# Moving a pair's expansion in front of the next pair's absorbing product, with another PSUM bank

**Profile.** One profiled execution on the slowest core, in us unless ns is written; L12 is line 12 of the kernel. 1 busy time (PEld: TensorE's weight loads), 2 busy tenths in 40 slices (PEclk: granted clock), 3 DMA queues, 4 the chain that ended last, 5 costly groups with the idle time before them and its releaser, 6 DMA issues. The chain is left out here.

```text
span 2071.2 us, 31916 instructions
## 1 busy us (share of the span) xinstructions
PE 1985.0 (96%) x10048; PEld 1538.7 (74%) x10048; DVE 1498.6 (72%) x3213; ACT 1041.0 (50%) x2387; POOL 1532.1 (74%) x1308
## 2 busy tenths in 40 slices
PE   5999999999999999889999999999999999969998
PEld 5667676666676667579998999899998888853443
DVE  6897888888887777656666666666666666549997
ACT  3333222222222222266666666666666656538996
POOL 3446777777776565598888888888888888726786
PEclk8999999999999999999999999999999999989999
DMA  4211433434532311263312121212211221115776
GB/s 135 67 54 65 124 110 105 122 105 106 122 87 72 105 65 46 71 207 122 90 50 60 42 65 45 64 42 64 60 50 47 59 56 46 38 43 127 176 165 142
DMA packets 241656, 177.06 MB, mean 85 GB/s; under 512 B 185146, under 2 KB 212308, under 8 KB 240596
## 3 DMA queue, kind: packets, MB, share of 16 engines
q1 hardware_dynamic: 239380, 166.64, 29.6%
q0 software_dynamic: 2112, 8.39, 1.2%
HBM read 95.81 MB, written 56.63 MB: 74 GB/s over the span
## 5 line engine op out<-in xcount | busy, mean ns | idle before, releaser
L482 POOL TENSOR_TENSOR rope<-rope,rope_sin 128x448 f32<-128x448 f32 x384 | 447.8, 1182 | 296.2 <-DVE rope_sin L741 229.2
L1005 POOL TENSOR_SCALAR probs<-probs,r_sum 128x375 f32<-128x375 f32 x448 | 553.4, 1240 | 133.7 <-DVE r_sum L1177 133.4
L1171 DVE TENSOR_REDUCE neg_max<-bank 128x1 f32<-128x375 f32 x448 | 243.9, 545 | 255.7 <-PE bank L1047 251.1
L1131 ACT CAST pT<-bank 125x384 fp32r<-125x384 f32 x448 | 215.4, 481 | 220.7 <-PE bank L1054 218.0
L1181 DVE TENSOR_TENSOR pT<-bank,pT 125x384 fp32r<-125x384 f32 x448 | 247.0, 552 | 69.0 <-ACT pT L1131 68.7
L1123 ACT ACTIVATE probs<-bank,neg_max 128x375 f32<-128x375 f32 x448 | 260.3, 581 | 46.5 <-DVE neg_max L1171 43.6
L738 DVE TENSOR_TENSOR rope<-bank,cos_q_sb 128x448 f32<-128x448 f32 x384 | 236.2, 615 | 55.7 <-PE bank L490 55.5
L616 ACT CAST q_high<-bank 128x448 fp32r<-128x448 f32 x128 | 68.0, 531 | 322.6 <-PE bank L490 322.6
L1054 PE MATMUL bank<-ident,probs 128*125 128x128 f32 x1344 | 223.8, 276 | 5.9 <-DVE pT L1181 3.1
L1054 PEld LDWEIGHTS bank<-ident,probs 128*125 128x125 f32 x1344 | 208.4, 188 | 15.4 <-issue 10.2
L488 PE MATMUL bank<-xT,WqT 128*128 128x448 f32 x512 | 200.0, 391 | 13.5 <-DVE xT L684 7.0
(11 more groups left out here) (122 smaller groups left out, 4409.7 us busy)
## 6 DMA issues: line engine op xcount, KB each, us to landing
absorbed_scratch<-absorbed SPq DMA_DIRECT2D x128, 224.0 KB, 2.1
s_then_weights_then_keys<-absorbed_scratch SPq DMA_DIRECT2D x128, 224.0 KB, 3.2
s_then_weights_then_keys<-in_L_ffn_w SPq DMA_DIRECT2D x8, 1024.0 KB, 6.3
wvo_scratch<-wvo_parts SPq DMA_DIRECT2D x16, 512.0 KB, 3.1
Wvo<-wvo_scratch POOLq DMA_DIRECT2D x4, 2048.0 KB, 9.1
s_then_weights_then_keys<-in_x SPq DMA_DIRECT2D x32, 224.0 KB, 2.6
x_rows<-in_x SPq DMA_DIRECT2D x28, 256.0 KB, 4.2
x_scratch<-x_rows SPq DMA_DIRECT2D x28, 256.0 KB, 2.1
```

The source lines that it names most:

```text
L482: nc.gpsimd.tensor_tensor(rope[:, v % RS, j, :], rope[:, v % RS, j, :], rope_sin[:, j, :], ALU.add).then_inc(summed, 1)
L1005: nc.gpsimd.tensor_scalar(probs[:, m % PR, :], probs[:, m % PR, :], r_sum[:, 1, m % LAG:m % LAG + 1], None, ALU.mult).then_inc(scaled, 1)
L1131: nc.scalar.copy(pT[:, 0, :, tile_cols(m)], probs_out(m)).then_inc(p_high, 1)
L1171: nc.vector.tensor_reduce(neg_max[:, m % LAG:m % LAG + 1], score_in(m), AX.X, ALU.max, negate=True).then_inc(maxed, 1)
```

**Starting point.**

- time, median of 3 runs (lowest to highest): 2071.79 us (2070.78 to 2072.83)
- the profiled execution: time, span: 2073.05 us, 2071.2 us
- TensorE (PE) busy: 1985.0 us, 96% of the span
- VectorE (DVE) busy: 1498.6 us, 72%
- GpSimd (POOL) busy: 1532.1 us, 74%
- ScalarE (ACT) busy: 1041.0 us, 50%
- expansion (L506), first to last start: 68.5 to 867.9 us

**Task.**

```python
q_hk  = (layernorm(x) @ Wq.T).reshape(B, S, H, K)          # query product
q_big = einsum('bshk,hkq->bshq', q_hk, w_kc_q)             # enlarged to 384 columns
q_big = apply_rope(q_big, sin_q, cos_q)                    # rotated
q_r   = einsum('bshq,hqr->bhsr', q_big, W_qr)              # absorbed to 64 columns
k_r   = einsum('bld,hdr->bhlr', rope(ctx_512), W_kr)
scores = einsum('bhsr,bhlr->bhsl', q_r, k_r)
# the kernel multiplies q_r by W_kr first (the expansion), so that scores = (q_r W_kr) . rope(ctx)
x = x + tanh(g_xattn) * (softmax(scores) @ ... @ Wo.T)
x = x + tanh(g_ffn) * ffn(layernorm(x))                    # ternary weights, int8-like activations
```

**Patch.** In even iterations the expansion moves from between the query product and the enlargement to behind the enlargement, directly in front of the absorbing product of the next pair. Its first half goes to bank 6, the query product's, instead of bank 7; its second half stays in the spare bank 5. So it now also waits until `q_low` of unit u = 2n+6 has read bank 6, the next query product (odd u) waits until ScalarE has copied the first half out of bank 6, and the absorbing product waits for ScalarE's copy of bank 7 (`q_r`) instead of the copy of the first half. ScalarE's copies follow the new order. One use of the spare bank for x moves from the third place in an iteration to a fourth. The work itself is the same.

```diff
--- before.py
+++ after.py
@@ -220,12 +220,14 @@
             return None
         if k != 1:
             return ("x", g, k // 2 * 3) if pos == 1 else None
-        places = (1, 2) if u % 2 == 0 else (0, 1)
+        places = (1, 3) if u % 2 == 0 else (0, 1)
         return ("x", g, 1 + places.index(pos)) if pos in places else None
 
     def spare_use(u, pos):
 
-        if pos == 0 and u % 2 == 0 and 6 <= u <= NU + 4:
+        if pos == 2:
+            if u % 2 or not 6 <= u <= NU + 4:
+                return None
             return "e", u // 2 - 3, None
         if u < PAIRED:
             return row_use(u, pos)
@@ -238,7 +240,7 @@
 
     start_uses = [("x", 0, b) for b in range(GB)]
     order = {use: n for n, use in enumerate(
-        start_uses + [spare_use(u, pos) for u in range(NU + 5) for pos in range(3) if spare_use(u, pos)])}
+        start_uses + [spare_use(u, pos) for u in range(NU + 5) for pos in range(4) if spare_use(u, pos)])}
 
     def use_number(kind, n, part=None):
         return order[(kind, n, part)]
@@ -412,6 +414,7 @@
                 load_wq(HR + 1)
                 load_kc(HR + 1)
             after_use(u, 2)
+            after_use(u, 3)
             if u == PAIRED - 2:
                 load_w(0)
             if job is not None:
@@ -501,7 +504,8 @@
                     mm = nc.tensor.transpose(out[:, i * S:(i + 1) * S], rows[:, n % 2, part, i * P:(i + 1) * P], ident[0:S, 0:S])
             if kind == "e":
                 pe.wait_ge(q_r_ready, n + 1)
-                for e, to in ((0, bank[:, 7, 0:GT]), (1, out[:, 0:GT])):
+                pe.wait_ge(qT_ready, min(2 * n + 7, NU))
+                for e, to in ((0, bank[:, 6, 0:GT]), (1, out[:, 0:GT])):
                     h = units[2 * n + e][0]
                     mm = nc.tensor.matmul(to, Wr[e * R:(e + 1) * R, h % HR, 3 * R:], q_r[e * R:(e + 1) * R, :],
                                           start=True, stop=True, tile_position=(e * R, 0))
@@ -521,6 +525,8 @@
             pe.wait_ge(wq_done, h + 1)
             if v >= 1:
                 pe.wait_ge(qT_ready, v)
+            if v % 2 and v >= 7:
+                pe.wait_ge(eff_ready, (v - 1) // 2 - 2)
             for i in range(KT):
                 mm = three(bank[:, 6, 0:GT], WqT[:, h % HR, 0, i, :], WqT[:, h % HR, 1, i, :], xT[:, 0, i, g, :], xT[:, 1, i, g, :],
                            i == 0, i == KT - 1)
@@ -543,7 +549,7 @@
                 h = units[2 * p + e][0]
                 pe.wait_ge(r_got[h % HR], 16 * (h // HR + 1))
             if p >= 1:
-                pe.wait_ge(eff_ready, p)
+                pe.wait_ge(q_r_ready, p)
             for m, j in enumerate(ORDER):
                 pe.wait_ge(summed, (2 * p + 1) * 3 + (m + 1))
                 for e in range(2):
@@ -562,9 +568,10 @@
             if 1 <= u <= NU:
                 enlarge(u - 1)
             spare(u, 1)
+            spare(u, 2)
             if u % 2 == 0 and 4 <= u < NU + 4:
                 absorb(u // 2 - 2)
-            spare(u, 2)
+            spare(u, 3)
 
     @block.scalar
     def _(act):
@@ -587,7 +594,7 @@
             if kind == "e":
                 if n >= 1:
                     act.wait_ge(kept[0], 16 * n)
-                nc.scalar.copy(absorbed[:, 0, :], bank[:, 7, 0:GT]).then_inc(eff_ready, 1)
+                nc.scalar.copy(absorbed[:, 0, :], bank[:, 6, 0:GT]).then_inc(eff_ready, 1)
                 if n >= 1:
                     act.wait_ge(kept[1], 16 * n)
                 nc.scalar.copy(absorbed[:, 1, :], src[:, 0:GT]).then_inc(spare_read, 1)
@@ -618,16 +625,17 @@
             spare(u, 1)
             if u % HR == 1 and u // HR + 2 < NG:
                 root(u // HR + 2)
-            for pos in range(3):
+            for pos in range(4):
                 if u + 1 < PAIRED and row_use(u + 1, pos):
                     normalise(*row_use(u + 1, pos)[1:])
+            spare(u, 2)
             if u % 2 == 0 and 4 <= u < NU + 4:
                 p = u // 2 - 2
                 act.wait_ge(q_r_made, p + 1)
                 if p >= 1:
                     act.wait_ge(spare_filled, use_number("e", p - 1) + 1)
                 nc.scalar.copy(q_r[:, :], bank[:, 7, 0:GT]).then_inc(q_r_ready, 1)
-            spare(u, 2)
+            spare(u, 3)
             if u == PAIRED - 1:
                 act.wait_ge(table_in, 64)
                 nc.scalar.activation(gate_x[:, :], gate_x[:, :], ACT.Tanh)
```

**After the run.** The edit cost 2.5% of the run time.

The changed kernel takes 2121.78 us (median of 4 runs, 2120.41 to 2123.48) against 2071.78 us: a ratio of 1.0246, 95% interval 1.0234 to 1.0259. It is 50 us slower. The profiled execution has a span of 2120.4 us, against 2071.2 us.

A forecast was written before the change was run, and what follows sets the result against it. TensorE was taken to bound the projecting stage. Waits for q_low (26 us) and ternary steps (14 us), less some 5 us of vanished waits, gave +35 us on 2071.78: 2107 us, range 2091 to 2120.

The forecast's parts named there:

- The closed chain through `q_low`: Projecting stage: expansion waits for q_low to read bank 6, so a pair takes 12.70 us, 0.42 more than 12.28.
- The saved switches: Projecting stage: one switch into and one out of fp32 fall away per pair, an estimated 0.2 us a pair.
- One price for 61 pairs: Projecting stage: each of 61 pairs waiting for a fresh q_low loses the same 0.42 us, 26 us in all.
- The weight jobs: Pairs with weight jobs: ternary steps of about 0.9 us delay the even q_low in 16 pairs, 14 us more.
- waits that should go: Projecting stage: TensorE's waits for the odd unit's q_low should vanish, some 5 us saved.
- The last part: Iterations 88 to 126, 19 pairs: the same 0.42 us lost in each pair, 8 us.

**Why the prediction had the direction and missed the size.**

The kernel became 50 us slower because the moved expansion needs two PSUM banks right after other work has filled them, and TensorE, the bound of the stage, stands until they are read. Two waits make most of it: the wait for `q_low` to read bank 6 (39.1 us in 50 waits of the trace), and the wait for VectorE to read the rows out of the spare bank (12.5 us in 8 waits). With `q_low` moved ahead in VectorE's order the kernel took 2080.0 us; with the early pairs' second half also sent to another bank it took 2067.0 us, faster than before. The same VectorE order in the kernel before changed nothing (ratio 0.9999). A smaller loss is not explained: in the early pairs enlargements wait 4.8 us for VectorE's rotation, where it was 0.4 us; with these pairs in the old order it was 0.2 us, and with another bank for the second half it stayed at 4.9 us.

**The closed chain through `q_low`: right, in kind and size.** The prediction said that the expansion would wait for `q_low` to read bank 6, since rotation and `q_low`, 4.67 us, outlast TensorE's query product and enlargement, so that a pair grows from 12.28 to 12.70 us. Without rows or weight job it measured 12.74. The rows to read were VectorE's: `q_low` starts with no idle time in front of it, so in that order of VectorE's work it cannot come sooner, however early TensorE asks.

**The saved switches: right in size.** Putting the two runs of fp32 matmuls side by side was to save 0.2 us a pair. With the wait for `q_low` taken away, a late pair took 12.07 to 12.15 us instead of 12.28: 0.13 to 0.21 us. That the switches in and out of fp32 gave it was not shown apart from the rest of the new place; these products are also the ones that use only half of the array.

**One price for 61 pairs: the step that failed.** The prediction took the 0.42 us of one late pair, without rows or weight job, for all 61 pairs and put nothing on the spare bank, so the nine early pairs (iterations 6 to 22) were given 3.8 us. They cost 17.6 us between the absorbing products of iterations 6 and 24; with only these pairs put back into the old order the kernel took 2105.2 us, and that stretch was back at 126.7 us. The reason stands in the code: in eight of those iterations TensorE, in the slot directly ahead of the new place, transposes rows of x into the spare bank, and the expansion's second half goes into the same bank. Before, the expansion stood a query product behind the filling of the iteration ahead; now it waits until ScalarE and then VectorE have read the one just made, 12.5 us in all. With `q_low` early, sending that half to another bank took the stretch from 144.2 to 132.6 us. Behind some of these waits TensorE's granted clock also fell (the rows are in the last section). The early pairs came out 14 us above their share of the forecast, which as a whole was 15 us short.

**The weight jobs: right in kind, sized too small.** The prediction gave the 32 pairs of iterations 24 to 88 22 us: 13 for the chain, 14 for ternary steps in front of 16 `q_low`, less 5 for waits that should go. They cost 29.2. The 5 us did not go, and that is most of the difference: even query products waited 5.3 us for the `q_low` of the odd unit before them, before and after the change. All 21 of these waits come behind an odd iteration with a `Wvo` product (a small weight product that also goes through the spare bank) or with the second step of a weight job, which the chain does not touch. And of the 16 ternary steps, put at 0.9 us each, twelve took 0.75 us and four 1.72 us, 16 us together; these four stand in front of the longest waits, 2.20 to 2.24 us.

**The last part: a little less than said.** Of the 19 pairs between iterations 88 and 126, the six that also hold a product for `Wvo` took 13.59 to 13.61 us before and after: the expansion waited at most 0.17 us for `q_low` there, against 0.56 to 0.60 us in the others. The part cost 6.4 us, not 8.

The sum thus missed by 14 us in the early pairs and 7 us in the jobs, gave back 2 us in the last part, and some 4 us were won outside these parts: the new kernel is 1.1 us ahead at the absorbing product of iteration 6, 52.0 us behind at that of iteration 126 and 49.2 us behind at the end of the span. Two other causes are ruled out: a loss in the new place as such would have left the time at 2115 us or more with `q_low` early, and it was 2080.0 us; and in no wait of the changed kernel's TensorE does a query product wait for ScalarE to copy the expansion out of bank 6.

**What to carry to other kernels.**

Before moving a product, list for every bank it writes what filled that bank last in the new order and which engine reads it out: the distance between the two in the new order, against that engine's row in the timeline, is the price. Do it for each stretch in which the neighbours differ, not for one clean pair, since a bank shared with another job has other neighbours there. Where the wait hangs on an engine that works in order, moving the one instruction that frees the bank ahead in its order can remove it: here 39.1 us of waits went to none.

**What the runs showed of the hardware.**

**Two half-height fp32 products run beside each other.** With the two 64-row halves of the expansion split by a wait, the second alone held TensorE for 0.94 us; both together took 0.95 us. The Trainium skill, "TensorE: Matmul & The Clock Gate", section "Part 3: Packing small matmuls — row/col tiling", says that matmuls at different tile positions run concurrently in the array; the trace agrees with its 0.94 and 0.95 us.

**A ternary step on VectorE and an addition on GpSimd that start together do not share.** Two such meetings in the kernel after, timeline of VectorE (L733) and GpSimd (L485), with the `q_low` and the expansion behind the first:

```profile
511.24 1.72 DVE L733 SCALAR_TENSOR_TENSOR s_then_weights_then_keys<-s_then_weights_then_keys,w_scale 128x512 bf16<-128x512 f32 x1
511.29 1.13 POOL L485 TENSOR_TENSOR rope<-rope,rope_sin 128x448 f32<-128x448 f32 x1 [0.58 <-DVE rope_sin L752]
...
512.89 0.61 DVE L786 TENSOR_TENSOR q_low<-bank,q_high 128x448 fp32r<-128x448 f32 x1
513.65 1.86 PE L510 MATMUL bank<-q_r,Wr 64*128 64x448 f32 x4 [2.20 <-DVE q_low L786]
...
527.95 0.75 DVE L733 SCALAR_TENSOR_TENSOR s_then_weights_then_keys<-s_then_weights_then_keys,w_scale 128x512 bf16<-128x512 f32 x1
528.00 1.69 POOL L485 TENSOR_TENSOR rope<-rope,rope_sin 128x448 f32<-128x448 f32 x1 [0.58 <-DVE rope_sin L752]
```

One of the two keeps its short time (1.13 or 0.75 us) and the other grows to about 1.7 us. VectorE shows the start 0.05 us ahead in both, and lost once and won once. The Trainium skill, "SBUF — State Buffer", section "SBUF: two separate sides", says that VectorE with two SBUF inputs and GpSimd reading SBUF take a shared pair of ports by an exclusive lock, that whichever starts first has it and that the loser waits; the trace agrees in the times, while the start that the profile shows did not tell which of the two won. The mean of all 32 ternary steps, 1.1 us, hides this; on a path that TensorE waits for, the long form counts.

**TensorE's clock fell behind some of these waits.** The stretches around the early pair shown above, by engine, in the kernel after (the granted clock stands behind the five busy times):

```profile
101.00:104.00 3.00, 1.26 (x7) 0.96 (x7) 2.94 (x6) 0.53 (x1) 2.37 (x3) 0.96 0.17 29
104.00:106.00 2.00, 1.83 (x6) 0.55 (x6) 1.93 (x9) 0.04 (x1) 0.14 (x1) 0.50 0.21 79
106.00:109.00 3.00, 3.00 (x15) 0.97 (x13) 2.99 (x6) 1.71 (x4) 1.93 (x2) 0.80 0.28 105
```

TensorE was busy 1.26 of 3 us, then ran at a granted clock of 0.50, the lower of its two levels (1.2 GHz), and the expansion took 1.87 us instead of 1.02. Five absorbing products of the kernel after took 3.06 to 4.6 us instead of 2.48, three of them in early pairs; in the kernel before none did, and none with `q_low` early and another bank for the early pairs. Over 60 to 190 us the granted clock was 0.95 after the change, 0.97 before it and 1.00 in that faster kernel. So some of these waits cost more than their own length.
